# Three folded pairs a round by accumulating transfers, and a copy within SBUF in place of VectorE's

## The chip, the core and the metric

The kernel runs on one core of a Trainium2 chip. The metric is the device time of one execution in microseconds; a profile of one execution shows what each engine and queue did in it. TensorE (PE) multiplies matrices into PSUM, VectorE (DVE) and ScalarE (ACT) work elementwise, GpSimd (POOL) builds small tables at the start here, and SyncE (SP) only issues transfers, which 16 DMA engines carry out.

## What is computed

For each of 2048 samples there are 40 fields of 64 values. All 780 pairs of fields are multiplied elementwise, a small network gives each pair a weight, and the weighted sum of the products is projected to one number:

```python
p = x[:, ROW, :]; q = x[:, COL, :]          # 780 pairs of 40 fields
inner = p * q
h = relu(einsum('bpe,he->bph', inner, W1) + b1)
logits = einsum('bph,oh->bpo', h, W2) + b2
attn = softmax(logits, axis=1)
pooled = sum(inner * attn, axis=1)
return pooled @ Wl.T + bl
```

## The kernel before

**Tiling.** Two samples, one in each half of the 128 partitions (64 embedding values each), make a duo. A step is two duos, a chunk 8 steps, a round 32 steps; there are 512 steps, 64 chunks and 16 rounds. Within a duo the 780 pairs are ordered by the distance of the two fields, so that the products of many pairs are one shifted elementwise multiplication. For that the 40 turned fields of a duo are followed in `xt` by a repetition of the first 20 (`EXT` = 60 columns for each duo).

**Stages of a step.** SP loads the rows of a chunk (`load_rows`, L284). VectorE turns them (`turn`, L637), appends the first twenty fields (`extend`, L645), scales them by Wl (`scale_rows`, L653), and makes the products of four steps at a time (`products`: two large instructions, L664, and a small one, L657, between them). TensorE runs the first layer of a step in two halves (`first_layer`, L446), each into one of three PSUM slots; ScalarE empties a slot with bias and ReLU into the tile `hidden`, a ring of 6 steps (`relu`, L543); TensorE scores the step from `hidden` by w2 (`score`, L473), adding 32 steps into one bank of logits. Once per chunk TensorE also makes the gram matrix, the weighted products of all fields (`gram_matrix`, L409), three steps ahead of the chunk's first step; ScalarE copies it out (L528), SP stores it with twelve transfers (`store_gram`, L295), and at a round's end SP loads the round's grams in another order (`load_gram`, L307). VectorE then takes the maximum of the round's logits (L693) and the weighted sums (L738, L746).

**Folded pairs.** In rounds 1 to 15, steps 16 and 17 are a folded pair. Their layers use weights sized by |w2| (`folded_layer`, L427), with the first halves of the hidden units of both steps in one tile and the second halves in the other. VectorE multiplies the first tile by a sign for each partition and adds the second in one instruction (`fold_hidden`, L708), and the sum is scored once with `sign_window` in place of two scores. `FOLD_SCORE_AT` = 5 places that score behind the layers of step 21, and `FOLD_ADD_AT` = 8 places the fold at step 24 of VectorE's own order.

**Order.** Each engine runs its own list in order and waits on semaphores; the lists are written out by hand. VectorE's list goes through the same step numbers as TensorE's, but runs ahead of it in time by up to some steps; the products of step s may be up to 16 steps ahead (`INNER_RING`). `SCORE_GAPS` lists the steps of a round behind which TensorE scores nothing, so that the scores keep their distance from the layers; the skipped scores of folded pairs leave further steps without one. SP's list is one loop over chunks: wait until chunk n is turned, load the rows of chunk n+2, store gram n (which waits for ScalarE's copy of it), and behind every fourth chunk load the round's grams.

## Time and profile before

| | us |
|---|---|
| median of 3 runs | 1079.37 (1079.04 to 1079.52) |
| the profiled execution | 1078.68 |
| its span, first to last instruction | 1076.9 |
| TensorE busy | 1068.5 |
| VectorE busy | 1032.9 |
| ScalarE busy | 945.6 |

The granted clock of TensorE was 0.997 of full speed over the span. Times in the profile count from the span's start. A row of a time line merges equal instructions (x16 is sixteen of them); its length runs to the end of the last, and as matmuls are pipelined a row can reach into the next, so that the distance from start to start is what one piece of work takes. "idle before" is time in which the engine waited, with what released it.

### The profile page before, as it was taken

How to read it: one execution, taken by the hardware profiler on the slowest of the kernel's cores; microseconds unless marked ns; L12 is line 12 of the kernel's file. 1: busy time of each engine (PE TensorE's matmuls, PEld its weight loads, DVE VectorE, ACT ScalarE, POOL GpSimd, SP SyncE). 2: the span in 40 equal slices, each digit the busy share in tenths (PEclk: the TensorE clock that was granted, in tenths of full speed). 3: DMA queues.
4: the chain of work that ended last, by engine and by line, in shares of the span. 5: the costliest groups of instructions: out<-in, count | busy, mean ns of one | idle time of the engine just before them, and what ended most of it. 6: DMA issues, size and time to landing. Idle time of an engine off the chain costs nothing.

```text
span 1076.9 us, 61911 instructions
## 1 busy us (share of the span) xinstructions
PE 1068.5 (99%) x28470; PEld 527.8 (49%) x28470; DVE 1032.9 (96%) x791; ACT 945.6 (88%) x1188; POOL 17.4 (2%) x25
## 2 busy tenths in 40 slices
PE   9999999999999999999999999999999999999997
PEld 4544444444444544445445544455444444554455
DVE  8999999999999999999999999999999999999993
ACT  6889898898988989889898998989889898898986
POOL 5100000000000000000000000000000000000000
PEclk9999999999999999999999999999999999999998
DMA  4231312313213222132222322223231322313201
GB/s 63 43 71 29 70 30 37 74 31 67 44 27 70 36 63 42 29 68 44 56 40 32 66 43 61 37 33 67 40 67 31 69 34 37 74 27 70 31 13 39
DMA packets 304448, 51.28 MB, mean 48 GB/s; under 512 B 300096, under 2 KB 300096, under 8 KB 304192
## 3 DMA queue, kind: packets, MB, share of 16 engines
q1 hardware_dynamic: 302688, 47.16, 24.9%
q8 instruction: 226, 3.70, 1.4%
q10 hardware_dynamic: 1504, 0.17, 0.1%
q14 instruction: 30, 0.25, 0.1%
HBM read 34.16 MB, written 13.12 MB: 44 GB/s over the span
## 4 chain that ended last, share of the span: by engine, by line
PE 96%; DVE 3%; ACT 0%; issue 0%; POOL 0%; POOLq 0%; ACTq 0%; DVEq 0%
PE slot L446 58%; PE logit_bank L473 29%; PE slot L409 4%; PE slot L427 4%; DVE inner L664 2%; PE logit_bank L482 0%; ACT hidden L543 0%; PE slot L510 0%; DVE xt L637 0%; DVE weighted L738 0%; DVE inner L657 0%; DVE x_scaled L653 0%; ACT weight L562 0%; DVE xt L645 0%; DVE exp_bias L728 0%
## 5 line engine op out<-in xcount | busy, mean ns | idle before, releaser
L543 ACT ACTIVATE hidden<-slot,b_col 128x780 f32<-128x780 f32 x963 | 821.1, 910 | 92.1 <-PE slot L446 91.7
L664 DVE TENSOR_TENSOR inner<-xt 128x3040 f32<-128x3040 f32 (+2 forms) x276 | 849.4, 3080 | 0.8 <-ACT xt L578 0.3
L446 PE MATMUL slot<-inner,w_turned 64*32 64x390 f32 x15424 | 737.9, 488 | 0.5 <-DVE inner L664 0.4
L446 PEld LDWEIGHTS slot<-inner,w_turned 64*32 64x32 f32 x15424 | 298.5, 107 | 310.7 <-issue 253.4
L473 PE MATMUL logit_bank<-hidden,w_window 64*32 64x390 f32 x7712 | 420.4, 487 | 0.2 <-ACT hidden L540 0.2
L473 PEld LDWEIGHTS logit_bank<-hidden,w_window 64*32 64x32 f32 x7712 | 152.0, 105 | 165.5 <-ACT hidden L543 69.3
L409 PEld LDWEIGHTS slot<-xt,x_scaled 64*40 64x40 f32 x4096 | 45.8, 117 | 41.7 <-issue 40.8
L528 ACT COPY gram_rows<-slot 128x640 f32<-128x640 f32 x64 | 44.3, 693 | 19.2 <-PE slot L409 18.9
L543 ACT ACTIVATE hidden<-slot,columns 128x780 f32<-128x780 f32 x60 | 51.4, 907 | 7.6 <-PE slot L427 7.6
L637 DVE STREAM_TRANSPOSE xt<-x_rows 128x640 f32<-128x640 f32 (+1 forms) x65 | 53.7, 827 | 2.5 <-DMA x_rows<-in_r_x 2.5
L409 PE MATMUL slot<-xt,x_scaled 64*40 64x40 f32 x4096 | 53.6, 205 | 0.7 <-issue 0.4
L427 PE MATMUL slot<-inner,w_sized 64*32 64x390 f32 x960 | 46.3, 487 | 0.0
L657 DVE TENSOR_TENSOR inner<-xt 128x160 f32<-128x160 f32 (+1 forms) x136 | 41.8, 307 | 0.0
L708 DVE SCALAR_TENSOR_TENSOR hidden<-hidden,columns 128x1560 f32<-128x1560 f32 x15 | 27.6, 1843 | 13.3 <-ACT hidden L543 13.3
L653 DVE TENSOR_SCALAR x_scaled<-xt,wl_col 128x640 f32<-128x640 f32 x63 | 34.4, 547 | 0.0
L427 PEld LDWEIGHTS slot<-inner,w_sized 64*32 64x32 f32 x960 | 21.4, 107 | 17.9 <-issue 4.4
L738 DVE SCALAR_TENSOR_TENSOR weighted<-weight,gram 128x380 f32<-128x380 f32 x32 | 28.0, 874 | 0.0
L693 DVE TENSOR_REDUCE exp_bias<-logits 128x2 f32<-128x780 f32 x15 | 14.5, 964 | 9.1 <-ACT logits L550 9.1
L645 DVE COPY xt<-xt 128x320 f32<-128x320 f32 (+1 forms) x64 | 20.5, 320 | 0.6
L562 ACT ACTIVATE weight<-logits,exp_bias 128x390 f32<-128x390 f32 x30 | 18.6, 620 | 0.0
L473 PE MATMUL logit_bank<-hidden,sign_window 64*32 64x390 f32 x240 | 13.0, 487 | 0.0
L720 DVE TENSOR_SCALAR hidden<-slot,b_col 128x390 f32<-128x390 f32 x1 | 0.6, 623 | 12.5 <-PE slot L446 12.5
(56 smaller groups left out, 80.9 us busy)
## 6 DMA issues: line engine op xcount, KB each, us to landing
x_rows<-in_r_x SPq DMA_DIRECT2D x252, 80.0 KB, 2.4
gram<-gram_dram SPq DMA_DIRECT2D x32, 400.0 KB, 3.7
gram_dram<-gram_rows SPq DMA_DIRECT2D x512, 12.5 KB
gram_dram<-gram_rows SPq DMA_DIRECT2D x256, 25.0 KB
x_rows<-in_r_x ACTq DMA_DIRECT2D x2, 60.0 KB, 2.2
x_rows<-in_r_x SPq DMA_DIRECT2D x2, 60.0 KB, 2.8
x_rows<-in_r_x SPq DMA_DIRECT2D x2, 20.0 KB, 1.7
x_rows<-in_r_x ACTq DMA_DIRECT2D x2, 20.0 KB, 2.1
```

The source lines that it names most:

```text
L409: last = nc.tensor.matmul(banks_of("gram", n)[j * TILE:j * TILE + FIELDS, at:at + FIELDS], x_scaled[n % SCALED_RING][rows, duo * FIELDS:(d ...
L427: last = nc.tensor.matmul(banks[to:to + QUAD, ab * BANK:ab * BANK + HALF], w1_sized[rows, part * QUAD:(part + 1) * QUAD], inner[rows, at:a ...
L446: last = nc.tensor.matmul(banks[to:to + QUAD, ab * BANK:ab * BANK + HALF], w1_turned[rows, part * QUAD:(part + 1) * QUAD], inner[rows, at: ...
L473: last = nc.tensor.matmul(logit_bank[g * QUAD:(g + 1) * QUAD, j * BANK:j * BANK + HALF], window[rows, first:first + QUAD], hidden[s % RING ...
L528: nc.scalar.copy(gram_rows[n % 2][:, :, :, :].rearrange("p a m n -> p a (m n)"), banks_of("gram", n)[:, :].rearrange("p (a n) -> p a n", a ...
L543: nc.scalar.activation(hidden[s % RING][:, half * PAIRS:(half + 1) * PAIRS].rearrange("p (a n) -> p a n", a=2), banks_of("layer", s, half) ...
L637: nc.vector.transpose(whole[:, duos, 0:FIELDS], x_rows[n % 2][:, first * BLOCK:last * BLOCK].rearrange("p (d f) -> p d f", f=FIELDS)).then ...
L653: nc.vector.tensor_scalar(x_scaled[n % SCALED_RING][:, :].rearrange("p (d f) -> p d f", f=FIELDS), whole[:, :, 0:FIELDS], wl_col[:, 0:1], ...
L657: nc.vector.tensor_tensor(window_view(inner, to + SHIFTS * SPAN, [[PAIRS, duos], [HALF, 2], [1, LAST]]), window_view(fields, at, [[EXT, du ...
L664: nc.vector.tensor_tensor(window_view(inner, to + half * HALF, [[PAIRS, duos], [SPAN, SHIFTS], [1, SPAN]]), window_view(fields, at + half ...
L708: nc.vector.scalar_tensor_tensor(out=hidden[t % RING][:, :], in0=hidden[t % RING][:, :], scalar=columns[:, 2 * QUAD:2 * QUAD + 1], in1=hid ...
L738: nc.vector.scalar_tensor_tensor(out=weighted[:, 0:main].rearrange("p (d i) -> p d i", i=SPAN), in0=weight[:, of:of + main].rearrange("p ( ...
```

## The change

Three things are changed.

- Folded pairs begin at steps 12, 16 and 22 of a round instead of step 16 alone. The addition is no longer VectorE's: VectorE multiplies the first tile by the sign in place (`sign_hidden`, at eight steps past the pair's first in its own order), and POOL, once that is done and ScalarE has made the second tile, issues a transfer within SBUF that adds the second tile to the first (`accum_op=ALU.add`, 128 x 1560 floats). The score waits for that transfer. It stands behind the layers of the seventh step after the pair's first instead of the fifth, the ring of `hidden` has 8 tiles instead of 6, and `SCORE_GAPS` is 10, 12, 14 instead of 13.
- From chunk 3 on the first twenty fields are appended by a transfer within SBUF that SP issues (`copy_rest`), at the head of its work for the chunk, instead of by VectorE. The chunk's first products wait for it.
- VectorE turns a chunk ten steps ahead of its first step instead of six.

```diff
@@ -50,7 +50,7 @@
     SINGLE_STEPS = 4
     PAIR_STEPS = 32
 
-    RING = 6
+    RING = 8
     INNER_RING = 16
     XT_RING = 3
     SCALED_RING = 2
@@ -200,13 +202,13 @@
             return inner_counts[s, half]
 
 
-        FOLD_AT = [16]
+        FOLD_AT = [12, 16, 22]
         FOLD_ROUND = 1
-        FOLD_ADD_AT = 8
-        FOLD_SCORE_AT = 5
+        FOLD_SIGN_AT = 8
+        FOLD_SCORE_AT = 7
         folded = [r * ROUND_STEPS + at for r in range(FOLD_ROUND, ROUNDS) for at in FOLD_AT]
         fold_of = {t + part: (t, part) for t in folded for part in range(2)}
-        SCORE_GAPS = (13,)
+        SCORE_GAPS = (10, 12, 14)
         plain = [s for s in range(STEPS) if s not in fold_of]
         scores_between, scores_behind, scored = {}, {}, []
         for s in range(STEPS + 1):
@@ -228,14 +230,15 @@
             return sum(s < r * ROUND_STEPS for s in scored)
 
 
-        TURN_AT = -6
+        TURN_AT = -10
+        COPY_FROM = 3
         SPREAD_AT = -2
         GRAM_AT = -3
 
         gram_after = {n * CHUNK_STEPS + GRAM_AT: n for n in range(2, CHUNKS)}
         gram_after.update({3: 0, 7: 1})
-        turn_after = {n * CHUNK_STEPS + TURN_AT: n for n in range(2, CHUNKS)}
-        turn_after[4] = 1
+        turn_after = {n * CHUNK_STEPS + TURN_AT: n for n in range(COPY_FROM, CHUNKS)}
+        turn_after.update({4: 1, 10: 2})
         spread_after = {n * CHUNK_STEPS + SPREAD_AT: n for n in range(1, CHUNKS)}
 
 
@@ -282,6 +285,11 @@
                     for part in range(2):
                         to, of = rows_of(n, half, part, 0, BLOCKS)
                         sp.dma_start(to, of).then_inc(x_loaded[n % 2], 16)
+
+            def copy_rest(n):
+                whole = xt[n % XT_RING][:, :].rearrange("p (d f) -> p d f", f=EXT)
+                sp.dma_start(whole[:, :, FIELDS:EXT], whole[:, :, 0:SPAN]).then_inc(
+                    rest_copied[n % 2], 16)
 
             def store_gram(n):
                 sp.wait_ge(slots_emptied, count_to("gram", n))
@@ -325,8 +333,10 @@
                 sp.dma_start(column[:, :], value.rearrange("(h o) -> h o", o=1).to_broadcast([P, 1])).then_inc(
                     offsets_loaded, 16)
             for n in range(CHUNKS):
+                sp.wait_ge(x_turned, n + 2)
+                if n >= COPY_FROM:
+                    copy_rest(n)
                 if n + 2 < CHUNKS:
-                    sp.wait_ge(x_turned, n + 2)
                     load_rows(n + 2)
                 store_gram(n)
                 if n % CHUNKS_PER_ROUND == CHUNKS_PER_ROUND - 1:
@@ -388,6 +398,12 @@
                 nc.gpsimd.tensor_copy(sign_window[rows, at:at + 1], columns[rows, 3 * QUAD:3 * QUAD + 1]).then_inc(
                     windows_ready, 1)
 
+            for n, t in enumerate(folded):
+                pool.wait_ge(hidden_signed, n + 1)
+                pool.wait_ge(slots_emptied, count_to("layer", t + 1, 1))
+                pool.dma_start(hidden[t % RING][:, :], hidden[(t + 1) % RING][:, :], accum_op=ALU.add).then_inc(
+                    pair_added[n % 2], 16)
+
         @block.tensor
         def _(pe):
             def wait_for_slot(*what):
@@ -451,7 +467,8 @@
 
             def score(s):
                 if s in fold_of:
-                    pe.wait_ge(hidden_folded, folded.index(s) + 1)
+                    n = folded.index(s)
+                    pe.wait_ge(pair_added[n % 2], 16 * (n // 2 + 1))
                     window = sign_window
                 else:
                     pe.wait_ge(slots_emptied, count_to("layer", s, 1))
@@ -632,6 +649,7 @@
                     dve.wait_ge(x_loaded[n % 2], 64 * (n // 2 + 1))
                 if n >= XT_RING:
                     dve.wait_ge(slots_filled, count_to("gram", n - XT_RING))
+                    dve.wait_ge(inner_ready, inner_to((n - XT_RING + 1) * CHUNK_STEPS - 1, 1))
                 duos = slice(first * BLOCK // FIELDS, last * BLOCK // FIELDS)
                 whole = xt[n % XT_RING][:, :].rearrange("p (d f) -> p d f", f=EXT)
                 nc.vector.transpose(whole[:, duos, 0:FIELDS],
@@ -647,6 +665,8 @@
             def scale_rows(n):
                 if n == 1:
                     dve.wait_ge(wl_ready, 1)
+                if n >= COPY_FROM:
+                    dve.wait_ge(x_turned, n + 2)
                 if n >= SCALED_RING:
                     dve.wait_ge(slots_filled, count_to("gram", n - SCALED_RING))
                 whole = xt[n % XT_RING][:, :].rearrange("p (d f) -> p d f", f=EXT)
@@ -674,8 +694,10 @@
                     dve.wait_ge(xt_ready, 1)
                 elif s == FIRST_DUOS // STEP_DUOS:
                     dve.wait_ge(rest_extended, 1)
+                elif in_chunk == 0 and n < COPY_FROM:
+                    dve.wait_ge(xt_ready, n + 1)
                 elif in_chunk == 0:
-                    dve.wait_ge(xt_ready, n + 1)
+                    dve.wait_ge(rest_copied[n % 2], 16 * ((n - COPY_FROM) // 2 + 1))
                 if s >= INNER_RING:
                     dve.wait_ge(slots_filled, count_to("layer", s + steps - 1 - INNER_RING, 1))
                 to = (s % INNER_RING) * STEP
@@ -701,13 +723,12 @@
                 dve.wait_ge(vectors_ready, 1)
                 nc.vector.transpose(columns[:, :], vectors[:, :]).then_inc(columns_ready, 1)
 
-            def fold_hidden(t):
+            def sign_hidden(t):
                 if t == folded[0]:
                     dve.wait_ge(columns_ready, 1)
-                dve.wait_ge(slots_emptied, count_to("layer", t + 1, 1))
-                nc.vector.scalar_tensor_tensor(
-                    out=hidden[t % RING][:, :], in0=hidden[t % RING][:, :], scalar=columns[:, 2 * QUAD:2 * QUAD + 1],
-                    in1=hidden[(t + 1) % RING][:, :], op0=ALU.mult, op1=ALU.add).then_inc(hidden_folded, 1)
+                dve.wait_ge(slots_emptied, count_to("layer", t, 1))
+                nc.vector.tensor_scalar(hidden[t % RING][:, :], hidden[t % RING][:, :],
+                                        columns[:, 2 * QUAD:2 * QUAD + 1], None, ALU.mult).then_inc(hidden_signed, 1)
 
             def keep_max(r):
                 nc.vector.tensor_scalar(stats[:, 0:STEP_DUOS, r], exp_bias[:, :], -1.0, b2_col[:, 0:1],
@@ -761,8 +782,8 @@
             for rows in (slice(0, HIDDEN), slice(HIDDEN, P)):
                 nc.vector.transpose(w1_turned[rows, :], w1_rows[0:HIDDEN, :]).then_inc(w1_ready, 1)
             for s in range(STEPS):
-                if s - FOLD_ADD_AT in folded:
-                    fold_hidden(s - FOLD_ADD_AT)
+                if s - FOLD_SIGN_AT in folded:
+                    sign_hidden(s - FOLD_SIGN_AT)
                 if s in group_at:
                     products(s, group_at[s])
                 if s == 12:
@@ -772,7 +793,8 @@
                 if s in turn_after:
                     turn(turn_after[s], 0, BLOCKS)
                 if s in spread_after:
-                    extend(spread_after[s], 0, CHUNK_DUOS)
+                    if spread_after[s] < COPY_FROM:
+                        extend(spread_after[s], 0, CHUNK_DUOS)
                     scale_rows(spread_after[s])
                 r, after = s // ROUND_STEPS - 1, s % ROUND_STEPS
                 if r >= 0:
```

## Rows read from the trace of the kernel before

**Rows 1.** page part 1: busy us (share), instructions, by engine.

```profile
PE 1068.5 (99%) x28470; PEld 527.8 (49%) x28470; DVE 1032.9 (96%) x791; ACT 945.6 (88%) x1188; POOL 17.4 (2%) x25
```

**Rows 2.** waits: engine, line, releaser: us in total, times, longest.

```profile
DVE hidden L708 <- ACT hidden L543: 13.3, 13, 1.3
...
DVE exp_bias L693 <- ACT logits L550: 9.1, 12, 1.0
```

**Rows 3.** time line, PE, 505 to 572: start, length, line, work.

```profile
505.39 1.55 PE L427 MATMUL slot<-inner,w_sized 64*32 64x390 f32 x32
506.70 0.89 PE L473 MATMUL logit_bank<-hidden,w_window 64*32 64x390 f32 x16
...
508.67 0.89 PE L473 MATMUL logit_bank<-hidden,w_window 64*32 64x390 f32 x16
509.32 2.99 PE L446 MATMUL slot<-inner,w_turned 64*32 64x390 f32 x64
512.13 0.89 PE L473 MATMUL logit_bank<-hidden,w_window 64*32 64x390 f32 x16
...
517.54 0.83 PE L409 MATMUL slot<-xt,x_scaled 64*40 64x40 f32 x64
...
538.91 1.52 PE L446 MATMUL slot<-inner,w_turned 64*32 64x390 f32 x32
...
571.57 1.55 PE L427 MATMUL slot<-inner,w_sized 64*32 64x390 f32 x32
```

**Rows 4.** time line of DVE, 510 to 527 (same columns).

```profile
510.15 1.84 DVE L708 SCALAR_TENSOR_TENSOR hidden<-hidden,columns 128x1560 f32<-128x1560 f32 x1 [1.00 <-ACT hidden L543]
...
518.62 0.83 DVE L637 STREAM_TRANSPOSE xt<-x_rows 128x640 f32<-128x640 f32 x1
519.38 3.28 DVE L664 TENSOR_TENSOR inner<-xt 128x3040 f32<-128x3040 f32 x1
...
526.05 0.32 DVE L645 COPY xt<-xt 128x320 f32<-128x320 f32 x1
526.28 0.54 DVE L653 TENSOR_SCALAR x_scaled<-xt,wl_col 128x640 f32<-128x640 f32 x1
526.75 3.31 DVE L664 TENSOR_TENSOR inner<-xt 128x3040 f32<-128x3040 f32 x1
```

**Rows 5.** time line of SP's queue of transfer issues, 452 to 531.

```profile
452.66 5.77 SPq L295 DMA_DIRECT2D gram_dram<-gram_rows  x12
461.58 0.83 SPq L307 DMA_DIRECT2D gram<-gram_dram  x2
...
519.15 4.76 SPq L295 DMA_DIRECT2D gram_dram<-gram_rows  x12
525.12 1.50 SPq L307 DMA_DIRECT2D gram<-gram_dram  x2
526.67 4.08 SPq L284 DMA_DIRECT2D x_rows<-in_r_x  x4
```

**Rows 6.** page parts 3 and 6: packets; issues, KB each, us to landing.

```profile
q1 hardware_dynamic: 302688, 47.16, 24.9%
...
x_rows<-in_r_x SPq DMA_DIRECT2D x252, 80.0 KB, 2.4
```

**Rows 7.** line 307, the gram loads, all 32: us from issue to landing.

```profile
DMA to landing us min/median/max: 2.9/3.7/6.1
```

**Rows 8.** one microsecond: busy PE, PEld, DVE, ACT, POOL; clock; DMA share; GB/s.

```profile
528.00:529.00 1.00, 1.00 (x38) 0.47 (x24) 1.00 (x1) 0.94 (x2) 0.00 (x0) 1.00 0.74 234
```

**Rows 9.** time line of POOL, start of the kernel.

```profile
6.70 0.18 POOL L354 COPY wl_col<-wl_col 64x1 f32<-64x1 f32 x1 [0.20 <-DMA wl_col<-in_L_rec_Wl]
6.94 1.04 POOL L356 COPY swap<-ident 128x64 f32<-128x64 f32 x1
...
14.86 1.67 POOL L366 TENSOR_SCALAR size<-w_rows 128x64 f32<-128x64 f32 x1
16.61 0.38 POOL L368 TENSOR_SCALAR sign<-size 128x64 f32<-128x64 f32 x1
```

More of the change, by code:

```diff
@@ L143, in pair_attention_kernel @@
         windows_ready = sem("windows_ready")
-        hidden_folded = sem("hidden_folded")
+        hidden_signed = sem("hidden_signed")
+        pair_added = [sem(f"pair_added{s}") for s in range(2)]
         b1_ready = sem("b1_ready")
@@ L156, in pair_attention_kernel @@
         xt_ready = sem("xt_ready")
+        rest_copied = [sem(f"rest_copied{s}") for s in range(2)]
         scaled_ready = sem("scaled_ready")
```

## Prediction

> **What bounds the kernel now.** I read the busy shares first [rows 1]: TensorE is busy 1068.5 of 1076.9 us, VectorE 1032.9, so the matmuls set the time and VectorE comes 36 us behind. Then the waits [rows 2]: in nearly all of VectorE's idle time inside the loop it waits for what TensorE has not reached yet (13.3 us ahead of the fold of L708, 9.1 us ahead of the maximum of L693). VectorE runs ahead. Then the time line of one round. A step takes TensorE 1.97 us, of which its score is 0.65 and its two layer halves 1.32 [rows 3]. Where a step has no score, four halves take 2.81 us instead of 2.63: ScalarE empties three slots more slowly than they are filled, which costs 0.19 us. From L427 of one round to L427 of the next is 66.18 us [rows 3]. VectorE's work in it is that less its two waits, 1.0 and 0.8 us [rows 2]: 64.4 us. Its lead I measure at the round's start: it begins the products of step 256 at 526.75 [rows 4], TensorE begins that step at 538.91 [rows 3]; the lead is 12.2 us. As the products of four steps take 6.67 us [rows 4], about 6.4 us of it is needed.
>
> **TensorE: what the change removes.** Three pairs of steps share a score where one pair did: 30 scores fewer, two in each of rounds 1 to 15, 1.31 us a round. By the order of the scores, written out, steps 10, 12, 14, 18 and 24 now have no score between their layers and the next step's, where only step 18 paid for that before (step 13's gap was filled by the gram). Four more times 0.19 is 0.76. TensorE's own round becomes 66.18 - 1.31 + 0.76 = 65.63 us; the gain is 0.55 a round, 8.3 us in all. That is the most that this change can give.
>
> **VectorE.** Out go one fused fold (1.84 us, 1.76 from start to start [rows 4]) and four appendings of the first twenty fields (0.23 from start to start, 526.05 to 526.28). In come three multiplications by the sign over 1560 elements. No row has this shape; L653, the same operation, takes 0.54 us for 640 elements in sixteen pieces, and L645 0.32 for 320 [rows 4], so more elements cost at most 0.69 ns each: 1.18 us above, and not under 0.54 below. I take 1.0, near the upper one but a little under it as the row is one piece. The round becomes 64.4 - 1.76 - 0.92 + 3.0 = 64.7 us, 0.9 under TensorE's. At 1.84 each, the fused price, it would be 67.2 and the bound; at 1.18 it is 65.3 and hidden. The turns, four steps earlier, cost the same 0.76; their loads were issued more than a chunk before. What hides all of this is VectorE's lead, and two things now depend on that lead.
>
> **First, the copy in SBUF caps the lead.** The copy of chunk n+1 is issued by SP behind the stores of gram n, and ahead of the loads of chunk n+3, which wait behind it. At a round's start SP does, in this order: wait for the gram of step 21, twelve stores, a wait until they have landed, two gram loads, then the copy. Step 21's gram begins at 517.54, 21.4 us before the next round's step 0 [rows 3] (21.6 after the change: one score less, one more, and one 0.19). SP's first store follows 1.6 us later [rows 5]. From the first store to the gram load takes 5.97 us here, 8.92 in the slowest round [rows 5], 6.7 on average over 15. Then the copy stands behind 800 KB: a gram load lands in 2.9 to 6.1, median 3.7 [rows 7], the second some 0.4 later. The copy itself is 128 x 16 runs of 80 bytes; a packet of that queue takes 0.249 x 16 x 1076.9 / 302688 us = 14.2 ns [rows 6], so 2048 of them on 16 engines take 1.8 us, and a whole transfer between 1.8 (all else overlapped) and 2.4 + 1.2, the x load of 640 packets [rows 6] and the packets more. From the gram load's issue to the copied fields: 5.1 to 7.7 us, and I take 6.5, between the two. VectorE's lead at the round's start is then at most 21.6 - 1.6 - 6.7 - 6.5 = 6.8 us, against 12.2 now. The ends are 3.4 and 8.9. For the other three chunks of a round, without a gram load, the same sum gives 10 us or more.
>
> **Second, the fold becomes a chain that needs the lead.** Before, VectorE folded in one instruction, and nothing stood between that and TensorE's score. Now it signs, POOL wakes, waits on ScalarE's flag (long set), makes the transfer, and 800 KB are added on the 16 DMA engines before TensorE may score. Behind that wait on TensorE's queue stand the gram and all later layers. Let A be the time from the sign's end to the score's release. Nothing in the trace accumulates. The nearest row is the gram load: 400 KB land in 3.7 us, least 2.9 [rows 7]; at the 234 GB/s of its middle [rows 8] another 400 KB take 1.7. POOL wakes in 0.2 us and its operations on 128 rows take 0.38 to 1.67 [rows 9]; I take 1.0. If the target must be read as well, 800 KB more add 3.4. So A lies between 2.9 + 1.7 + 0.2 = 4.8 and 3.7 + 1.7 + 0.2 + 1.67 + 3.4 = 10.7. I take 7.0: 6.6 by the medians and 0.4 because the third chain of a round runs beside the gram load.
>
> The three pairs differ in what they are given. Pair 22 is signed as VectorE's step 30, behind all of a round's work but a turn and a scaling (1.23 us [rows 4]): 63.5 us after the round's first products. TensorE wants its score behind the layers and score of step 29, which is 0.65 for that score, 0.9 for the gram (0.83 [rows 3] and its start) and 2 x 1.97 for two steps, 5.5 us before the round's end: at 60.1. With a lead D it has D - 3.4 us. The same count gives pairs 12 and 16 about D - 0.7 and D - 0.8. With a lead of 6.8 a chain of 7.0 does not fit pair 22, and only just fails the others.
>
> **The sum.** TensorE waits S a round. A wait behind step 21 also delays the next step 0 against the copy, so it lifts the cap: the lead is 6.8 + S on average, and pair 22 has 6.8 + S - 3.4. Setting S = A - (3.4 + S) gives S = (7.0 - 3.4) / 2 = 1.8 us. A round costs 1.8 - 0.55 = 1.25 us more; fifteen of them 18.8 us. The profiled execution took 1078.68 us (span 1076.9), 0.7 under the median of 1079.37. Forecast: 1078.7 + 18.8 = 1097.5, say **1097**. S decides the sign: under 0.55, that is A under 4.5 with this cap, the change gains.
>
> **Rivals.**
> *The chain fits* (the other side). If the copy lands as early as its bound, the lead is 8.9, and pair 22 has 5.5 us against a chain of 4.8 at best. Then S is 0 and the time 1078.7 - 8.3 = 1070. For it: the lead today is 12.2, and the gram load's least landing is 2.9. Against: it needs both bounds at once or nearly so. The Trainium skill, "DMA: Bandwidth & Descriptors", section on the SWDGE path, prices a transfer issued by GpSimd at 2.0 us plus its bytes over 436 GB/s: an estimate of 3.8 us for these 799 KB, A about 4.0, S about 0.3, and 1075 us; no run here shows such a transfer. I give this rival 0.20.
> *POOL is held behind VectorE's products.* POOL's multiplication took 1.67 us beside VectorE and one of like shape 0.38 [rows 9], as if it had waited for one instruction of VectorE's. A products instruction now lasts 3.3 us [rows 4]. If making the transfer waits like that, A is 10.3; pairs 12 and 22 both stall, 1.4 and 2.8 us a round, and the time is 1078.7 + 15 x (4.2 - 0.55) = 1133. The Trainium skill, "SBUF — State Buffer", section "Who interferes with whom", says that an instruction with two SBUF inputs takes only the read side of what VectorE shares with GpSimd, and that making descriptors needs the write side (inferred there). That speaks against this rival; the rows of POOL at the start are operations that read SBUF and can't tell. I give it 0.09.
> *It comes out even*, with S near 0.55 (A near 4.5, or a cap near 9): 1077 to 1081. 0.05.
> That the 30 scores are not saved can't be: the order of the scores is fixed when the program is made.
>
> **How the numbers follow.** Forecast 0.66, with an own range of 1081 (S 0.7) to 1120 (S 3.3). What a measurement of this kernel can tell from no change is about 0.2%, 2.2 us. Faster 0.20, same 0.08 (the even case and the upper edge of the gain), slower 0.72. The range takes in the gain and the forecast's own range, and leaves out the held POOL and what lies beyond the bounds: 1069 to 1120.
>
> **What would show it.** Scores: 422 groups of 16 matmuls in place of 482 with the window of w2, 45 with the sign window in place of 15. TensorE idle ahead of the sign window's matmuls, released by a DMA into the hidden tile: about 27 us in all, most of it at step 29. VectorE idle ahead of the first products of a round, released by the DMA into xt: nearly nothing at the other chunks. The sign near 1.0 us. Accumulating transfers landing in about 6 us. I am wrong if TensorE shows no such wait (then the lead was larger or the chain shorter), if the sign takes 1.6 us or more, or if the products of a round's start make TensorE wait.

## The result, and the profile after

The changed kernel takes 1164.28 us (1162.76 to 1167.60), the one before 1079.20; the ratio is 1.0794, with a 95% interval of 1.077 to 1.0819. It is slower, as forecast, but by 85 us where 18 were forecast, and outside the range. The profiled execution has a span of 1162.6 us and a mean granted clock of 0.988 (0.997 before). Of the runs below, one of the kernel with the early copy was in the slow state (1157.58 us) and is left out of its ratio; without it that kernel's median is 1133.70 in place of 1134.93.

The page of the changed kernel, its busy shares, the DMA queues (packets, MB, share of 16 engines) and the chain that ended last; they answer to [rows 1] and [rows 6]:

```profile
PE 1093.0 (94%) x27990; PEld 539.2 (46%) x27990; DVE 1035.8 (89%) x760; ACT 945.5 (81%) x1188; POOL 58.5 (5%) x70
...
q1 hardware_dynamic: 428592, 57.15, 31.3%
q0 software_dynamic: 6480, 35.95, 16.2%
q8 instruction: 223, 3.65, 1.3%
...
PE 62%; DVE 14%; DMA 13%; issue 6%; SPq 3%; ACT 1%; DVEq 0%; POOL 0%; ACTq 0%; POOLq 0%
```

TensorE is busy for 94% of the span where it was for 99%, and although it has 480 matmul records fewer, its busy time grew by 25 us; its idle time grew by 61 (69.6 us against 8.4). By an estimate from the granted clocks, (1 - 0.988) x 1162.6 = 14.0 us against 3.2 before, some 11 of the 25 go with the lower clock. VectorE does what it did. In the chain of work a sixth is now waits for transfers and for the queue that issues them: DMA 13%, SP's queue 3%, where there was none. The queue q0 is new: 35.95 MB of additions, 16.2% of all engines' time.

The waits of the changed kernel (engine, line, releaser: us in total, times, longest), which answer to [rows 2]:

```profile
DVE inner L684 <- DMA xt<-xt: 94.6, 30, 10.5
...
PE logit_bank L490 <- DMA hidden<-hidden: 30.4, 16, 3.8
...
ACT gram L589 <- DMA gram<-gram_dram: 11.9, 4, 4.3
...
PE slot L443 <- issue: 6.9, 3, 2.8
PE slot L425 <- issue: 6.8, 5, 3.0
DVE exp_bias L715 <- ACT logits L567: 6.2, 3, 3.7
PE slot L462 <- issue: 6.1, 9, 1.3
PE slot L462 <- DVE inner L684: 5.7, 4, 2.3
...
PE logit_bank L490 <- issue: 1.9, 5, 0.7
```

Four kinds are new or grew. VectorE waits 94.6 us for the copied fields, 30 times. TensorE waits 30.4 us for the addition, 16 times. And TensorE stands idle for 21.7 us (6.9 + 6.8 + 6.1 + 1.9) with nothing that releases it ("issue"), in four of its stages; before, that was 0.4 us. And it waits for products, 5.7 us in the layers of L462 and 7.6 in all, where it was 0.4. VectorE's old waits for TensorE, which were its lead, are nearly gone: the fold's has vanished, the maximum's went from 9.1 to 6.2.

One round's end in the changed kernel. SP's issues (start, length), as in [rows 5]:

```profile
554.94 5.10 SPq L303 DMA_DIRECT2D gram_dram<-gram_rows  x12
561.22 1.73 SPq L315 DMA_DIRECT2D gram<-gram_dram  x2
562.99 0.60 SPq L291 DMA_DIRECT2D xt<-xt  x1
563.63 7.75 SPq L287 DMA_DIRECT2D x_rows<-in_r_x  x4
```

VectorE's work at the same time (last brackets: idle before, releaser), as in [rows 4]:

```profile
560.70 3.32 DVE L684 TENSOR_TENSOR inner<-xt 128x3040 f32<-128x3040 f32 x1
563.93 1.03 DVE L730 TENSOR_SCALAR hidden<-hidden,columns 128x1560 f32<-128x1560 f32 x1
564.88 0.84 DVE L655 STREAM_TRANSPOSE xt<-x_rows 128x640 f32<-128x640 f32 x1
565.64 0.51 DVE L673 TENSOR_SCALAR x_scaled<-xt,wl_col 128x640 f32<-128x640 f32 x1
568.04 3.33 DVE L684 TENSOR_TENSOR inner<-xt 128x3040 f32<-128x3040 f32 x1 [1.89 <-DMA xt<-xt]
```

POOL's time line, the addition's issue:

```profile
565.26 0.98 POOL L404 DMA_DIRECT2D hidden<-hidden  x1 [14.46 <-DVE hidden L730]
```

TensorE's time line, the last plain score and the pair's:

```profile
569.20 0.86 PE L490 MATMUL logit_bank<-hidden,w_window 64*32 64x390 f32 x16
572.42 0.89 PE L490 MATMUL logit_bank<-hidden,sign_window 64*32 64x390 f32 x16 [2.35 <-DMA hidden<-hidden]
```

SP issues the copy at 562.99, behind the gram loads of 561.22; VectorE has finished the round's work at 566.1 and waits until 568.04 for it. Pair 22 is signed from 563.93, POOL issues the addition at 565.26, it lands near 572.4, and TensorE, whose last plain score ends at 570.06, stands for 2.35 us. Both steps are those of the prediction.

### The profile page after: what moved, and what is told of

It is laid out like the page before. It is cut to its first block, busy times and chain, and to the rows that moved or that the text cites. A ratio compares the mean times of both kernels' runs of the same rounds, so it can differ in the third digit from the quotient of the medians.

```text
span 1162.6 us, 61130 instructions
## 1 busy us (share of the span) xinstructions
PE 1093.0 (94%) x27990; PEld 539.2 (46%) x27990; DVE 1035.8 (89%) x760; ACT 945.5 (81%) x1188; POOL 58.5 (5%) x70
## 3 DMA queue, kind: packets, MB, share of 16 engines
q0 software_dynamic: 6480, 35.95, 16.2%
## 4 chain that ended last, share of the span: by engine, by line
PE 62%; DVE 14%; DMA 13%; issue 6%; SPq 3%; ACT 1%; DVEq 0%; POOL 0%; ACTq 0%; POOLq 0%
PE slot L462 33%; PE logit_bank L490 18%; DVE inner L684 11%; DMA hidden<-hidden 9%; PE slot L443 7%; DMA xt<-xt 4%; PE slot L425 3%; SPq L303 3%; DVE hidden L730 1%; ACT hidden L560 1%; DVE inner L677 1%; DMA gram_dram<-gram_rows 1%; DVE weighted L759 0%; SPq L315 0%; PE logit_bank L499 0%
## 5 line engine op out<-in xcount | busy, mean ns | idle before, releaser
L684 DVE TENSOR_TENSOR inner<-xt 128x3040 f32<-128x3040 f32 (+2 forms) x276 | 848.4, 3091 | 97.3 <-DMA xt<-xt 94.6
L560 ACT ACTIVATE hidden<-slot,b_col 128x780 f32<-128x780 f32 x843 | 716.2, 911 | 114.2 <-PE slot L462 113.8
L462 PE MATMUL slot<-inner,w_turned 64*32 64x390 f32 x13504 | 670.8, 493 | 13.6 <-issue 6.1
L462 PEld LDWEIGHTS slot<-inner,w_turned 64*32 64x32 f32 x13504 | 274.4, 107 | 300.6 <-issue 237.7
L490 PE MATMUL logit_bank<-hidden,w_window 64*32 64x390 f32 x6752 | 392.9, 490 | 2.2 <-issue 1.9
L560 ACT ACTIVATE hidden<-slot,columns 128x780 f32<-128x780 f32 x180 | 153.4, 910 | 29.7 <-PE slot L443 27.4
L443 PE MATMUL slot<-inner,w_sized 64*32 64x390 f32 x2880 | 148.7, 496 | 8.5 <-issue 6.9
L404 POOL DMA_DIRECT2D hidden<-hidden x45 | 40.6, 902 | 1061.3 <-DVE hidden L730 765.7
L443 PEld LDWEIGHTS slot<-inner,w_sized 64*32 64x32 f32 x2880 | 62.4, 107 | 66.1 <-issue 37.3
L490 PE MATMUL logit_bank<-hidden,sign_window 64*32 64x390 f32 x720 | 46.5, 500 | 30.5 <-DMA hidden<-hidden 30.4
L730 DVE TENSOR_SCALAR hidden<-hidden,columns 128x1560 f32<-128x1560 f32 x45 | 46.2, 1027 | 0.0
```

The source lines that it names most:

```text
L404: pool.dma_start(hidden[t % RING][:, :], hidden[(t + 1) % RING][:, :], accum_op=ALU.add).then_inc(pair_added[n % 2], 16)
L443: last = nc.tensor.matmul(banks[to:to + QUAD, ab * BANK:ab * BANK + HALF], w1_sized[rows, part * QUAD:(part + 1) * QUAD], inner[rows, at:a ...
L462: last = nc.tensor.matmul(banks[to:to + QUAD, ab * BANK:ab * BANK + HALF], w1_turned[rows, part * QUAD:(part + 1) * QUAD], inner[rows, at: ...
L490: last = nc.tensor.matmul(logit_bank[g * QUAD:(g + 1) * QUAD, j * BANK:j * BANK + HALF], window[rows, first:first + QUAD], hidden[s % RING ...
L560: nc.scalar.activation(hidden[s % RING][:, half * PAIRS:(half + 1) * PAIRS].rearrange("p (a n) -> p a n", a=2), banks_of("layer", s, half) ...
L684: nc.vector.tensor_tensor(window_view(inner, to + half * HALF, [[PAIRS, duos], [SPAN, SHIFTS], [1, SPAN]]), window_view(fields, at + half ...
```

## The experiments

Two theories. *The lead*: the copy caps VectorE's lead, the chain of sign, addition and score needs more than that, and the difference is the loss. *The crowded DMA engines*: the additions occupy all 16 engines so long that whatever else has to be moved is late, TensorE's own instructions too, whoever waits for the additions.

### Copy ahead of the stores

```diff
-                if n >= COPY_FROM:
-                    copy_rest(n)
                 if n + 2 < CHUNKS:
                     load_rows(n + 2)
+                if COPY_FROM <= n + 1 < CHUNKS:
+                    sp.wait_ge(x_turned, n + 3)
+                    copy_rest(n + 1)
                 store_gram(n)
```

> The changed kernel with one thing moved: SP issues the copy of chunk n+1 ahead of the stores of gram n, not behind them. Theory of the lead: the copy no longer caps VectorE's lead, the chain of sign, transfer and score fits again, and nearly all of the 85 us go: 1072 to 1085 us, with almost no idle of VectorE ahead of the products. Theory of the crowded DMA engines: the accumulating transfers still fill all 16 engines for some 4 us each (200 GB/s at a share of 1.0 in the changed kernel's trace) and hold up what else moves, TensorE's own instructions among it: over 1110 us, with TensorE still idle without a releaser.

Measured: 1134.93 us, ratio 1.0512 (1.0492 to 1.0532). The late copy was worth 29 us of the 85 and no more; 56 remain. Some 10 of the 29 go with the granted clock, by the same estimate (0.988 of 1162.6 us against 0.997 of 1130.6). Its waits (engine, line, releaser: us in total, times, longest):

```profile
DVE exp_bias L716 <- ACT logits L568: 67.0, 14, 6.9
...
ACT gram L590 <- DMA gram<-gram_dram: 30.2, 13, 3.4
...
PE slot L426 <- issue: 11.5, 10, 1.6
...
PE slot L444 <- issue: 9.9, 7, 2.5
...
PE logit_bank L491 <- issue: 7.8, 6, 1.9
...
PE slot L463 <- issue: 5.6, 9, 1.2
...
PE logit_bank L491 <- DMA hidden<-hidden: 2.8, 3, 1.3
```

VectorE has its lead again (it waits 67.0 us for TensorE's logits, and not at all for the copied fields), and the chain fits: TensorE waits 2.8 us for the additions. The idle time without a releaser is larger than before, 34.8 us. So the theory of the lead explains its part, and the larger part stands without it. ScalarE also waits 30.2 us for the gram of the round: the gram load is late.

### Copy alone

Against the changed kernel, one pair a round is folded by VectorE as before; the late copy and the early turn stay.

```diff
-        FOLD_AT = [12, 16, 22]
+        FOLD_AT = [16]
...
-        SCORE_GAPS = (10, 12, 14)
+        SCORE_GAPS = (13,)
```

> The kernel before with the copy in SBUF and the early turn alone; one pair a round, folded by VectorE as before. Both theories: no accumulating transfer, so little is lost. The lead is capped at a round's start near 7 us, a little over the 6.4 that the products need: 1078 to 1088 us. Over 1095 would mean that the cap by itself is the larger part of the loss.

Measured: 1085.22 us, ratio 1.0053 (1.0035 to 1.007). VectorE waits for the copied fields 15 times, once a round:

```profile
DVE inner L676 <- DMA xt<-xt: 45.7, 15, 4.3
...
PEld slot L455 <- DVE inner L676: 23.8, 73, 2.5
```

That is the cap as predicted. VectorE's lead at a round's start, from the start of its products to TensorE's first weight load for them, is 6.2 us in the mean of the 15 rounds (3.8 to 7.2), where the prediction had 6.8 and the kernel before has 11.3. From the gram load's issue to those products it takes 5.8 to 7.4 us, where 6.5 was taken. It leaves TensorE just short of products here and there (23.8 us of weight loads released by products, 11.0 before). By itself it costs 6 us.

### No copy

```diff
-        COPY_FROM = 3
+        COPY_FROM = CHUNKS
+        TURN_FROM = 3
...
-        turn_after = {n * CHUNK_STEPS + TURN_AT: n for n in range(COPY_FROM, CHUNKS)}
+        turn_after = {n * CHUNK_STEPS + TURN_AT: n for n in range(TURN_FROM, CHUNKS)}
```

> The changed kernel without the copy: VectorE appends the first twenty fields again, at two steps' lead; three pairs by accumulating transfers. Theory of the lead: no cap, so 1072 to 1085 us (VectorE then has as much work in a round as TensorE, 65.6 us). Theory of the crowded DMA engines: over 1105 us, as the transfers are the same.

Measured: 1130.18 us, ratio 1.0478 (1.0461 to 1.0496). Three additions a round cost 51 us with no copy in the kernel at all, 5 less than with an early one.

### Additions that nobody waits for

The making of the two tiles `pad` is left out here.

```diff
+            idle = [r * ROUND_STEPS + at for r in range(1, ROUNDS) for at in (16, 20, 26)]
+            for n, t in enumerate(idle):
+                pool.wait_ge(slots_emptied, count_to("layer", t, 1))
+                pool.dma_start(pad[0][:, :], pad[1][:, :], accum_op=ALU.add).then_inc(pad_added, 16)
+                pool.wait_ge(pad_added, 16 * (n + 1))
```

> The kernel before, with 45 accumulating transfers of the same size added at like places, between two tiles that nothing else uses and that no other engine waits for. Theory of the lead: nothing waits for them, so 1079 us, within 2. Theory of the crowded DMA engines: they cost by themselves, 10 to 40 us, and TensorE shows idle times without a releaser while one is under way.

Measured: 1152.32 us (1139.65 to 1154.19), ratio 1.0656 (1.0598 to 1.0714). Nothing in this kernel depends on the additions, and they cost 73 us, more than either theory had (at most 40). This decides that they cost by themselves, whatever the lead is. TensorE's waits without a releaser in it:

```profile
PE slot L459 <- issue: 25.2, 16, 2.9
...
PE logit_bank L486 <- issue: 12.6, 8, 3.1
...
PE slot L422 <- issue: 2.5, 3, 0.9
```

Its microseconds around one addition, which POOL issued at 542.75 (busy of PE, PEld, DVE, ACT, POOL with counts; granted clock; DMA share; GB/s):

```profile
543.00:544.00 1.00, 0.97 (x19) 0.24 (x23) 1.00 (x1) 1.00 (x2) 0.61 (x1) 1.00 0.00 0
544.00:545.00 1.00, 1.00 (x29) 0.24 (x13) 1.00 (x1) 0.18 (x1) 0.00 (x0) 1.00 0.98 200
545.00:546.00 1.00, 1.00 (x78) 0.89 (x80) 1.00 (x2) 0.05 (x1) 0.00 (x0) 1.00 1.01 200
...
547.00:548.00 1.00, 0.64 (x14) 0.10 (x1) 1.00 (x1) 1.00 (x2) 0.00 (x0) 1.00 0.98 193
548.00:549.00 1.00, 0.00 (x0) 0.00 (x0) 1.00 (x1) 0.58 (x1) 0.00 (x0) 1.00 0.41 71
549.00:550.00 1.00, 0.00 (x0) 0.00 (x0) 1.00 (x3) 0.00 (x0) 0.00 (x0) 1.00 0.13 15
550.00:551.00 1.00, 0.57 (x16) 0.42 (x23) 1.00 (x1) 0.00 (x0) 0.00 (x0) 0.96 0.23 28
551.00:552.00 1.00, 1.00 (x21) 0.43 (x13) 1.00 (x1) 0.00 (x0) 0.00 (x0) 0.50 0.42 73
```

TensorE's time line there:

```profile
545.82 1.54 PE L459 MATMUL slot<-inner,w_turned 64*32 64x390 f32 x32
547.15 0.49 PE L486 MATMUL logit_bank<-hidden,w_window 64*32 64x390 f32 x1
550.43 0.56 PE L486 MATMUL logit_bank<-hidden,w_window 64*32 64x390 f32 x8 [2.79 <-issue]
```

From 544 to 548 the addition moves 200 GB/s with every DMA engine busy (share 0.98 to 1.01). TensorE works on until 547.6, then stops in the middle of a score, after one of 16 matmuls, waiting for no other engine, and goes on at 550.43. VectorE does not stop. After the pause TensorE runs at the lower of its two clock levels (0.50 in the microsecond from 551).

What it lacks is its own program. The instruction queue on the page of this kernel (packets, MB, share of 16 engines):

```profile
q8 instruction: 226, 3.70, 1.3%
```

Each of its transfers, or fetches, is 16,384 bytes. Their count goes with TensorE's instructions: one fetch for 257 of the 58,048 that this trace has of TensorE (56,940 matmuls and weight loads, and 1108 for semaphores and the like), one for 256 of the 57,088 in the changed kernel (223 fetches, above). In the trace of this kernel the fetches begin at 532.24, 541.28, 548.15 and 551.76; the third, at 548.15, is over at 549.05, and TensorE resumes 1.4 us later. The gap of 6.9 us ahead of it covers most of the addition, as the one of 9.0 us before covers the addition before.

The other pauses are of the same kind. From 60 us after the start to 40 us before the end, TensorE starts no instruction for over 0.9 us in 22 places (in the kernel before in none). In all 22 the instruction that follows is the 193rd of a block of 256, counting TensorE's instructions as the trace has them, and in all 22 it starts 1.2 to 1.7 us after a fetch has ended. So TensorE stands where the next piece of its program is due, and goes on when that has come. Over the whole runs (computed from the traces' records; the last column adds up, from the 16th block on, the times from one start to the next at those places, one in each block):

```
kernel                          median us between fetches   gaps over 6.5 us   us at the places
before                                     4.6                      3                4.6
plain copies, unused                       4.6                     12               10.6
additions in spaced quarters, unused       4.6                     12               12.3
additions, unused                          4.8                     31               56.8
additions in short runs, unused            4.7                     33               44.1
changed kernel                             4.9                     38               37.9
```

The span of this kernel is 73.8 us longer than before, and 52 of them stand at these places. From the start of an addition's first row to the start of its last, the 45 additions span 187 us of this run; were the fetches' starts spread evenly, 37 of the 226 would lie within, and 9 do. In the 2.5 us that follow an addition's first row none begins (22 by an even spread), in the fifth microsecond 33 do (9 by an even spread): the fetches come when an addition is nearly over. The Trainium skill ("DMA: Bandwidth & Descriptors", section "Queues, rings and completion order") says that each engine takes turns between its queues a packet at a time. How the rows of an addition are packed can't be seen here, but a fetch waits for more than one of them: a row takes about 0.5 us (4.09 us below, over the 8 rows of an engine), and the fetch came 2 us later than its usual 4.6.

### Plain copies that nobody waits for

```diff
-                pool.dma_start(pad[0][:, :], pad[1][:, :], accum_op=ALU.add).then_inc(pad_added, 16)
+                pool.dma_start(pad[0][:, :], pad[1][:, :]).then_inc(pad_added, 16)
```

> The kernel before with the 45 unused transfers again, as plain copies in place of additions; same size, same queue, same places. If it is the addition that keeps the engines occupied (200 GB/s at a share of 1.0), a copy of the same bytes is over in some 2 us, TensorE's stock of instructions lasts, and the time is 1079 to 1090 us. If any transfer of this size within SBUF does it: 1120 us or more, as for the additions (1152).

Measured: 1087.42 us, ratio 1.0085 (1.0052 to 1.0119): 8 us, not 73. The software queue on the page of the kernel with additions (packets, MB, share of 16 engines):

```profile
q0 software_dynamic: 6480, 35.95, 16.0%
```

And on the page of the kernel with copies:

```profile
q0 software_dynamic: 6480, 35.95, 8.6%
```

The bytes are the same. An addition keeps each engine for 0.160 x 1150.7 / 45 = 4.09 us, a copy for 0.086 x 1085.1 / 45 = 2.07. TensorE's idle time without a releaser is 5.0 us with copies, 40.3 with additions. Twice the occupation costs nine times the time. The fetches wait for the copies too (5 begin in their first 2 us, where 19 would by an even spread, and 23 in the third), but TensorE stands far less: the places where a fetch is due take 10.6 us with copies and 56.8 with additions. It seems that what TensorE still has of its program covers most of a delay of 2 us and not one of 4.

### The same additions in spaced quarters

```diff
+                for quarter in range(4):
+                    pool.wait_ge(slots_emptied, count_to("layer", t + quarter, 1))
+                    columns_of = slice(quarter * HALF, (quarter + 1) * HALF)
+                    pool.dma_start(pad[0][:, columns_of], pad[1][:, columns_of], accum_op=ALU.add).then_inc(pad_added, 16)
```

> The kernel before with each of the 45 unused additions cut into four of 128 x 390, one behind each of four steps: the same bytes added, but never more than about 1 us of it at a time, then some 1 us of nothing. If TensorE stalls because its next instructions wait behind one long occupation of the DMA engines, the stalls go: 1079 to 1090 us. If what costs is the number of bytes added, or the making of transfers on POOL (now 180): 1130 us or more.

Measured: 1099.44 us, ratio 1.0179 (1.0154 to 1.0204), between the two expectations. The same bytes added, in pieces of 1.2 us (20.1% of 1092.6 us over 180), cost 20 us in place of 73; the idle time without a releaser is 6.2 us. It is the unbroken occupation that costs most. Of what is left, part is the gram of the round: ScalarE waits 11.7 us for it (1.0 before), and TensorE 4.5 us for ScalarE (L461). The rest is not settled.

### The same additions in short runs

```diff
-        pad = [sb(f"pad{s}", [P, STEP]) for s in range(2)]
+        pad = [sb(f"pad{s}", [P, 12, STEP // 12 + 2]) for s in range(2)]     # 130 of each 132 are added
```

> The kernel before with the 45 unused additions made of runs of 520 bytes in place of 6240: the same bytes, still all at once. If what holds TensorE's instructions up is a single long run ahead of them on an engine, 1079 to 1100 us; if it is all that is queued, about 1150 us as with long runs, or more, as short runs move more slowly.

Measured: 1159.07 us, ratio 1.0741 (1.0714 to 1.0768). Runs of 520 bytes don't help. They keep each engine for 7.0 us an addition (27.2% of 1153.8 over 45), and the gaps between fetches are as with long runs. So it is not one long run that stands in the way. But the time is not made up as with long runs: TensorE's idle time without a releaser is 24.7 us in place of 40.3, and it waits 23.3 us for ScalarE (L459), which waits 35.6 us for a late gram load. How far what is queued, and how far the longer occupation, holds the fetches can't be told from this run.

### Two pairs folded by VectorE

```diff
-        FOLD_AT = [16]
-        SCORE_GAPS = (13,)
+        FOLD_AT = [8, 16]
+        SCORE_GAPS = (5, 13)
```

The copy in SBUF, ahead of the stores, and the early turn come with it.

> No accumulating transfer: the kernel before with two pairs a round (8 and 16) folded by VectorE, and the copy in SBUF issued ahead of the gram's stores, which frees the 0.9 us a round that the second fold needs part of. Theory of the crowded DMA engines: copies of short runs disturb little; TensorE's round is 66.18 - 0.65 + 0.19 = 65.7 us, so 1079 - 15 x 0.46 = 1072 us, and 1068 to 1078 with what the copies cost. If the copies crowd the engines too: over 1082.

Measured: 1077.05 us (10 runs, 1076.09 to 1078.39), ratio 0.9981 (0.9972 to 0.999). The only one here that is faster than the kernel before, by 0.2%. The thought was that the time which the copy frees on VectorE pays for a second fold there; no run has the second fold without the copy, so that is argued, not shown. Of the 7 us that TensorE's shorter round promised 2 arrive, or 3 against the next kernel, which has the copy alone.

### Early copy alone

The kernel before with the copy ahead of the stores and the early turn; one pair a round, folded by VectorE.

```diff
-        TURN_AT = -6
+        TURN_AT = -10
+        COPY_FROM = 3
...
+                if COPY_FROM <= n + 1 < CHUNKS:
+                    sp.wait_ge(x_turned, n + 3)
+                    copy_rest(n + 1)
```

> The kernel before with the copy in SBUF, issued ahead of the gram's stores, and the early turn; one pair a round, folded by VectorE. The late copy alone cost 6 us (1085). If that was the cap on VectorE's lead, it goes: 1078 to 1081 us, and VectorE no longer waits for xt. If it was the copies' own load on the DMA engines, it stays: 1083 to 1087.

Measured: 1080.34 us (11 runs), ratio 1.0014 (1.0005 to 1.0023). Of the late copy's 6 us, the cap was some 5, and 1.5 stay with the copies issued early.

### The changed kernel with plain copies, late and early

```diff
-                pool.dma_start(hidden[t % RING][:, :], hidden[(t + 1) % RING][:, :], accum_op=ALU.add).then_inc(
+                pool.dma_start(hidden[t % RING][:, :], hidden[(t + 1) % RING][:, :]).then_inc(
```

> The changed kernel with its 45 additions made plain copies (the first tile is then lost from those pairs' scores): the same waits, the same bytes, half the time on the engines. Theory of the crowded DMA engines: most of what the additions cost goes; 8 us remain for copies of this size, the late copy's 6 and more for the chain, less the 8 us that the scores save: 1083 to 1105 us. Theory of the lead: the chain shortens only from 7.6 to some 5.3 us and the cap stays, so most of the 85 us stay: over 1125.

> The changed kernel with plain copies in place of the additions (the first tile is lost from those pairs' scores) and the copy of the first twenty fields ahead of the gram's stores: neither a slow addition nor a cap. Both theories: what is left is TensorE's saving of 8 us against 8 us for the load of such copies: 1072 to 1084 us. Over 1090 means a cost that neither theory has.

Measured: 1111.55 us, ratio 1.0315 (1.0294 to 1.0336), with the copy of the fields late as in the change, and 1094.15 us, ratio 1.0136 (1.0118 to 1.0153), with it early. The first lies between the theories, the second above both. Together with the two kernels that add they make a square:

| us | 45 plain copies | 45 additions | difference |
|---|---|---|---|
| fields copied early | 1094.2 | 1134.9 | 41 |
| fields copied late (the change) | 1111.6 | 1164.3 | 53 |
| difference | 17 | 29 | |

The slow addition is worth 41 to 53 us, the late copy 17 to 29; 15 us are left with neither, though 30 scores are saved, a cost that neither theory had. In that corner TensorE's idle without a releaser and ScalarE's wait for the gram stand out among the waits:

```profile
ACT gram L590 <- DMA gram<-gram_dram: 12.1, 9, 2.3
...
PE slot L426 <- issue: 3.2, 8, 1.6
...
PE slot L463 <- issue: 1.9, 5, 0.7
...
PE logit_bank L491 <- issue: 1.5, 1, 1.5
```

The gram load lands in 5.3 us in the median there, 3.7 before [rows 7], and ScalarE's mending of the gram at step 28, which before waited 0.7 us at most, holds its ReLUs up nine times. That is another transfer that lands late beside 780 KB on the same engines. The fetches have a part too: the places where TensorE's next block is due take 18.4 us in this kernel, 4.6 before.

### Quarters in the changed kernel

```diff
+                for quarter in range(4):
+                    pool.wait_ge(slots_emptied, count_to("layer", t + 1 + quarter, 1))
+                    of = slice(quarter * HALF, (quarter + 1) * HALF)
+                    pool.dma_start(hidden[t % RING][:, of], hidden[(t + 1) % RING][:, of], accum_op=ALU.add).then_inc(
+                        pair_added[n % 2], 16)
```

with the copy ahead of the stores.

> The changed kernel, whole in what it computes, with each addition cut into four that follow one another a step apart, and the copy ahead of the gram's stores. Theory of the crowded DMA engines: as the unused quarters cost 20 us and the scores save 8, 1088 to 1105 us in place of 1135 with whole additions. Theory of the lead: the chain ends two steps later than before, so it is no better than 1135.

Measured: 1125.08 us, ratio 1.0431 (1.0415 to 1.0446); 10 us better than whole additions, and well over what was expected. The idle time without a releaser fell from 34.8 to 9.3 us (the three lines below and 0.6 at L465), and the places where a fetch is due take 20.0 us, against 52.3 with whole additions and the early copy. Instead TensorE waits for the pair:

```profile
PE logit_bank L493 <- DMA hidden<-hidden: 25.0, 14, 3.0
...
PE slot L446 <- issue: 3.6, 3, 1.6
PE slot L428 <- issue: 3.5, 4, 1.3
...
PE logit_bank L493 <- issue: 1.6, 2, 0.8
```

Pieces that leave room for the fetches make the chain longer than the place of the score allows. Both theories hold in this one: one cost is traded for the other.

## Why the prediction was right or wrong

- **What bounds the kernel**: right: with the early copy alone VectorE is busy 14 us less (1018.8) and the time is no shorter (1080.34).
- **TensorE's scores**: 422 with w2 (6752 / 16 records) and 45 with the sign window (720 / 16), as worked out. That the round gets 0.55 us shorter was never seen: in the kernel with two folds, 0.46 was expected and (1079.1 - 1077.05) / 15 = 0.14 came, or 0.22 against the early copy alone.
- **VectorE**: the sign takes 1.027 us, 1.0 was taken. Its work in all changed by 3 us (1035.8 against 1032.9).
- **The cap**: 6.5 us were taken from the gram load's issue to the copied fields at a round's start; 561.22 to 568.04 is 6.8. Without additions that holds in every round (5.8 to 7.4 us, under "Copy alone"); in the changed kernel it is 9.7 to 11.5 in 5 of the 14 rounds in which VectorE waits, beyond the upper end of 7.7. VectorE's lead at a round's start, 6.8 + 1.8 in the prediction, is 8.5 in the mean. "For the other three chunks ... 10 us or more" was off: there are 30 waits and not 15, some of them at other chunks. Issuing the copy early gives back 17 to 29 us.
- **The chain**: 7.0 us were taken for A; the additions land 7.3 us after their issue in the median (6.3 to 10.2), and POOL issues 0.3 after the sign's end, so it is 7.6. TensorE's wait for it is 30.4 us of idle; about 27 were forecast.
- **The step that failed** is the sum: it takes TensorE's own round as "65.63 us" and adds only S. It charged the additions to those that wait for them. The unused additions cost 73 us with nobody waiting, 52 of them where TensorE's next instructions are due. TensorE's program comes through the same DMA engines, and no term stood for that, though q8 was on the page. What the cap and the chain were sized at, 27 us, is about what the late copy turned out to be worth; the missing term is the 41 to 53 us of the addition, with the late gram beside it.
- **The rivals**: *the chain fits* didn't come. By the Trainium skill's formula ("DMA: Bandwidth & Descriptors", section "Anatomy of one DMA — SWDGE (gpsimd) path") such a transfer is estimated at 3.8 us; unused plain copies landed in 5.0 us and unused additions in 6.6, so the measurements decide against it for both. *POOL is held behind VectorE's products* didn't come either: POOL's instruction takes 0.86 us in the median, 1.06 at most, and the one at 608.51 took 0.86 while a products instruction ran from 608.13 for 3.32. That agrees with the rule of the Trainium skill ("SBUF — State Buffer", section "Who interferes with whom") that the prediction cites. *It comes out even*: no.
- **What would show it**: I had written that I would be wrong if TensorE showed no wait for the additions; it showed it. Another sign on the list did come: at the starts of three rounds TensorE waited for products, 3.5 us in all. Nothing in that list looked for idle time without a releaser, which is where the loss was.

What stays open: the additions' 73 us are not all accounted for. In that run 52 us stand at the places where TensorE's next block is due, and the granted clock (0.986 of 1150.7 us against 0.997 of 1076.9) stands for some 16.1 - 3.2 = 13 more, by an estimate; that kernel's one execution at a clock of 0.996 took 1139.65 us, the three at 0.986 to 0.989 over 1152. If the two don't overlap, some 9 us are not placed. That TensorE stands for late fetches, and that the fetches begin late while an addition moves, is shown by the 22 pauses and by the fetches' starts. Why a fetch waits for several rows is not, nor why an addition costs more where nobody waits for it (73 us, 65 more than a plain copy) than in the changed kernel (41 to 53 more).

## What to carry to other kernels

A transfer costs whoever shares the DMA engines with it, not only who waits for it; an engine that issues 57,000 instructions was one of those here, so look at the instruction queue on the page before adding long transfers to a kernel with a busy TensorE. To price a new kind of transfer, first run it unused beside the old kernel: it takes one run and separates its load from its latency. And where a queue issues in order, a transfer that someone needs soon does not belong behind a wait for something else: moving one copy ahead of twelve stores gave back 29 us.

## What was not expected of the hardware

- An addition within SBUF occupies the DMA engines for 4.09 us, a plain copy of the same 780 KB for 2.07; its rate in the trace is 200 GB/s at a share of 1.0.
- TensorE can stop in the middle of a run of matmuls, with all operands ready, for 2.8 us, because its next instructions have not been fetched: the 22 pauses of the unused additions end 1.2 to 1.7 us after a fetch, all at the same place of a block of 256; and after the one shown its granted clock was at the lower level, 0.50, for the microsecond that follows (and in the changed kernel the mean is 0.988).
- Cutting the runs of an addition from 6240 to 520 bytes raised its occupation from 4.09 to 7.0 us.
